# A Swin block on one core: 128 units written out, and the order of work inside a unit changed

### What does this kernel compute?

```python
h = layernorm(x, norm1_g, norm1_b)
hw = windows(roll(h, -3, -3))                       # 2048 windows of 49 tokens
q, k, v = split_heads(hw @ qkv_w + qkv_b)           # 16 heads of 8 channels
attn = softmax(q * 8 ** -0.5 @ k.T + rel_bias + shift_mask)
x = x + unroll(merge_heads(attn @ v) @ proj_w + proj_b)
m = gelu(layernorm(x, norm2_g, norm2_b) @ fc1_w + fc1_b)   # 128 -> 512
out = x + m @ fc2_w + fc2_b                                # 512 -> 128
```

### What does the change do?

The loops are gone: `UNITS` is 128 and `TURNS` is 1, so that each engine's program has all 128 units one after another and every wait is on a constant. The loads and stores on the DMA queue are written out in the same way. Inside a unit, the order changes. VectorE does the residual of group 1 behind the maxima and the turn back instead of ahead of them. Its second-norm moments stand behind the maxima of group 2, and only the statistics stay in group 1. GpSimd normalises the second norm in three pieces, signals twice, and does group 2's division ahead of the reciprocal deviation and group 3's in the midst of the normalising. The three transposes of the second half, `Tb`, move into group 0 of the next unit, ScalarE evicts them ahead of that group's exponentials, and `Tb` stands first in the bank rotation. Both halves of fc2 are split, so that a part of each lies ahead of the score maxima and the rest behind. In group 2 the wait for the evictions of Q and K stands behind the first part of fc2, and in group 0 the wait for `Tb` behind fc1's fourth chunk.

```diff
@@ -42,7 +42,9 @@
 SCALE = HD ** -0.5
 TOK = 2 * IMG
 BUFS = 4
-UNITS = 8
+PER_PAIR = 8
+BODY = 16
+UNITS = BODY * PER_PAIR
 UTOK = TOK * WS
 NWIN = 2 * IMG // WS
 GROUPS, ROWS = 4, 4
...
@@ -119,8 +121,8 @@
 
     hidden = [f"H{c}" for c in range(8)]
     front = ["T0a", "T0b", "Qa", "Qb", "Ka", "Kb", "Va", "Vb", "T1a", "T1b"]
-    unit = [*hidden, "Pa", "Pb", "Qa", "Qb", "Ka", "Kb", "Fa", "Va", "Vb", "T1a", "T1b", "Fb", "Ta", "Tb"]
-    back = [*((0, x) for x in hidden[:4]), (1, "Pa"), (1, "Pb"), *((0, x) for x in hidden[4:]), (0, "Fa"), (0, "Fb"),
+    unit = ["Tb", *hidden, "Pa", "Pb", "Qa", "Qb", "Ka", "Kb", "Fa", "Va", "Vb", "T1a", "T1b", "Fb", "Ta"]
+    back = [(0, "Tb"), *((0, x) for x in hidden[:4]), (1, "Pa"), (1, "Pb"), *((0, x) for x in hidden[4:]), (0, "Fa"), (0, "Fb"),
             (1, "Ta"), (1, "Tb"), *((1, x) for x in hidden), (1, "Fa"), (1, "Fb")]
 
     def plan(uses):
...
@@ -311,12 +314,14 @@
         def rows_of(s, j):
 
 
-            base = s * (2 * IMG)
-            return ((base + (WS * j + SHIFT), 0, WS - SHIFT), (base + (WS * j + WS) % IMG, WS - SHIFT, SHIFT))
+            pair, unit = divmod(j, PER_PAIR)
+            base = s * (BODY * 2 * IMG)
+            return ((base + (pair * 2 * IMG + WS * unit + SHIFT), 0, WS - SHIFT),
+                    (base + (pair * 2 * IMG + (WS * unit + WS) % IMG), WS - SHIFT, SHIFT))
 
         def in_range(row, n):
 
-            return row if isinstance(row, int) else row.with_bounds(min_val=0, max_val=NS * 2 * IMG - n)
+            return row if isinstance(row, int) else row.with_bounds(min_val=0, max_val=PAIRS * 2 * IMG - n)
 
         def addresses(sp, s, units):
 
...
@@ -395,29 +400,21 @@
                         bias_max32[first:first + N, PAIR * r:PAIR * r + PAIR].rearrange("q (e k) -> q e k", e=2),
                         scratch[1].rearrange("(r p e) q k -> p r q e k", p=2, e=2)[b, r]).then_inc(bias_in, 16)
             for j in range(UNITS):
-                wait_apart(sp, *read_count(0, (j, "Pb")))
-                load(sp, rows_of(*divmod(j + 3, UNITS)), j + 3)
+                sp.wait_ge(*read_count(0, (j, "Pb")))
+                load(sp, rows_of(0, (j + 3) % UNITS), j + 3)
                 if j >= 2:
-                    wait_apart(sp, *read_count(0, (j, "Fb")))
+                    sp.wait_ge(*read_count(0, (j, "Fb")))
                     store(sp, rows_of(0, j - 2), j - 2)
-            with sp.Fori(1, NS) as s:
-
-                past, rows = addresses(sp, s - 1, (6, 7)), addresses(sp, s, range(UNITS))
-                ahead = addresses(sp, (s + 1) & (NS - 1), (0, 1, 2))
-                for j in range(UNITS):
-                    wait_apart(sp, *read_count(s, (j, "Pb")))
-                    load(sp, rows[j + 3] if j < UNITS - 3 else ahead[j + 3 - UNITS], j + 3)
-                    wait_apart(sp, *read_count(s, (j, "Fb")))
-                    store(sp, rows[j - 2] if j >= 2 else past[j + 6], j + 2)
             for j in range(2):
                 sp.wait_ge(*read_count(0, ("back", j, "Fb")))
-                store(sp, rows_of(NS - 1, j + 6), j + 2)
+                store(sp, rows_of(TURNS - 1, UNITS - 2 + j), j + 2)
             for j in range(BUFS):
-                sp.wait_ge(y_out[j], STORED + 2 * MOVED * NS)
-                sp.wait_ge(x_in[j], MOVED * (2 * NS + 1 if j < BUFS - 1 else 2 * NS))
+                sp.wait_ge(y_out[j], STORED + 2 * MOVED * PAIRS)
+                sp.wait_ge(x_in[j], MOVED * (2 * PAIRS + 1 if j < BUFS - 1 else 2 * PAIRS))
 
         @block.gpsimd
         def _(pool):
+            pool.memset(xn2[:], 0.0).then_inc(normed[1], 1)
             pool.memset(minus_half[:], -0.5).then_inc(consts_set, 1)
             pool.wait_ge(consts_set, 1)
 
...
@@ -442,7 +439,7 @@
                 for t in slots:
                     last = pool.tensor_scalar(dst[:, t, :], src[:, t, :], moments[i][:, t, 0:1], rstd[i][:, t:t + 1],
                                               ALU.subtract, ALU.mult)
-                if slots[-1] == WS - 1:
+                if slots[-1] == WS - 1 or i == 1 and slots[-1] == HALVES[0] - 1:
                     last.then_inc(normed[i], 1)
 
             def add_proj_bias(j, n):
...
@@ -451,7 +448,7 @@
                                    ALU.add).then_inc(x_biased, 1)
 
             def add_fc2_bias(j, n):
-                pool.wait_ge(normed[1], n)
+                pool.wait_ge(normed[1], 2 * n + 1)
                 pool.tensor_tensor(X2[j][:], X2[j][:], bfc2[:].unsqueeze(1).to_broadcast([TOK, WS, C]),
                                    ALU.add).then_inc(x2_biased, 1)
 
...
@@ -476,15 +473,18 @@
                     divide_heads(group + 1)
                     normalise(0, X[nxt], xn1, n1, range(3, WS))
                     add_proj_bias(nxt, n1)
+                    divide_heads(group + 2)
                     inverse_deviation(1, n2)
-                    divide_heads(group + 2)
-                    normalise(1, X2[past], xn2, n2, range(WS))
+                    normalise(1, X2[past], xn2, n2, range(HALVES[0]))
+                    normalise(1, X2[past], xn2, n2, range(HALVES[0], HALVES[0] + 1))
                     divide_heads(group + 3)
+                    normalise(1, X2[past], xn2, n2, range(HALVES[0] + 1, WS))
                     add_fc2_bias(past, n2)
             divide_heads(LAST)
-            inverse_deviation(1, NS * UNITS + 1)
-            normalise(1, X2[BUFS - 1], xn2, NS * UNITS + 1, range(WS))
-            add_fc2_bias(BUFS - 1, NS * UNITS + 1)
+            inverse_deviation(1, TURNS * UNITS + 1)
+            normalise(1, X2[BUFS - 1], xn2, TURNS * UNITS + 1, range(HALVES[0]))
+            normalise(1, X2[BUFS - 1], xn2, TURNS * UNITS + 1, range(HALVES[0], WS))
+            add_fc2_bias(BUFS - 1, TURNS * UNITS + 1)
 
         @block.scalar
         def _(act):
...
@@ -560,10 +560,12 @@
             v_out(0, ("front", "Vb"), 1, 0)
             norm1_out(0, ("front", "T1a"), 0)
             norm1_out(0, ("front", "T1b"), 1)
-            with act.Fori(0, NS) as s:
+            for s in range(TURNS):
                 for j in range(UNITS):
                     odd = (j + 1) % 2
                     for g in range(GROUPS):
+                        if g == 0:
+                            norm2_out(s, (j, "Tb"), 1)
                         probabilities(g, s * UG + (4 * j + g))
                         if g == 0:
                             for c in range(8):
...
@@ -580,7 +582,7 @@
                             norm1_out(s, (j, "T1a"), 0)
                             norm1_out(s, (j, "T1b"), 1)
                             norm2_out(s, (j, "Ta"), 0)
-                            norm2_out(s, (j, "Tb"), 1)
+            norm2_out(0, ("back", 0, "Tb"), 1)
             for c in range(8):
                 hidden(0, ("back", 0, f"H{c}"), c)
             norm2_out(0, ("back", 1, "Ta"), 0)
...
@@ -643,11 +645,14 @@
             last.then_inc(bias_ready, 1)
             dve.wait_ge(bias_ready, 1)
 
-            def layernorm_stats(i, src, n):
+            def layernorm_stats(i, src):
 
                 for t in range(WS):
                     last = dve.bn_stats(stats[i][:, t, :], src[:, t, :])
                 last.then_inc(stats_done[i], 1)
+
+            def layernorm_moments(i, n):
+
                 wait_apart(dve, stats_done[i], n)
                 for t in range(WS):
                     last = dve.bn_aggr(moments[i][:, t, :], stats[i][:, t, :])
...
@@ -748,15 +755,17 @@
                         shift_rows((g + 1) % GROUPS, group + 1)
                         turn_heads(group)
                         invert_sums(group)
-                        if g == 1:
-                            residual(s, (j,), past, u4 + (j - 1), s * (2 * MOVED) + (STORED + MOVED * ((j - 1) // BUFS)))
                         maxima((g + 2) % GROUPS, group + 2)
+                        if g == 2:
+                            layernorm_moments(1, u4 + (j + 1))
                         turn_back((g - 1) % GROUPS, group, oT[(j if g else j - 1) % 2])
                         if g == 0:
-                            dve.wait_ge(x_in[nxt], s * (2 * MOVED) + MOVED * (1 + (j + 2) // BUFS))
-                            layernorm_stats(0, X[nxt], u4 + (j + 3))
+                            dve.wait_ge(x_in[nxt], s * (UNITS // BUFS * MOVED) + MOVED * (1 + (j + 2) // BUFS))
+                            layernorm_stats(0, X[nxt])
+                            layernorm_moments(0, u4 + (j + 3))
                         if g == 1:
-                            layernorm_stats(1, X2[past], u4 + (j + 1))
+                            residual(s, (j,), past, u4 + (j - 1), s * (UNITS // BUFS * MOVED) + (STORED + MOVED * ((j - 1) // BUFS)))
+                            layernorm_stats(1, X2[past])
                         if g == 2:
                             dve.wait_ge(x2_biased, u4 + (j + 1))
                             mlp_out(s, (j,), 0, older)
...
@@ -808,14 +818,13 @@
```

(105 more changed lines are left out.)

### What did one profiled run look like?

How to read it: one execution, slowest core, us unless ns; L and a number is a source line. 1 busy time by engine, 2 the same in 40 slices (tenths; PEclk the granted TensorE clock), 3 DMA queues, 4 the chain that set the end, 5 groups by cost and what they waited for, 6 DMA issues and landing times.

```text
span 4554.3 us, 211911 instructions
## 1 busy us (share of the span) xinstructions
PE 4201.6 (92%) x88985; PEld 3155.2 (69%) x88985; DVE 3761.9 (83%) x8676; ACT 3025.4 (66%) x4390; POOL 2701.0 (59%) x3362
## 2 busy tenths in 40 slices
PE   3999999999999999999999999999999999999998
PEld 0676777777777776776777677676776777677676
DVE  2788888888888888888888888888888888888886
ACT  0676666667667666666667667666766766666665
POOL 0655656656566565665665665665665656566565
PEclk9999999999999999999999999999999999999999
DMA  2010110111010110110101101101101101011011
GB/s 55 13 28 25 28 28 25 27 28 26 26 28 26 26 28 25 28 27 25 28 25 28 28 24 28 28 24 28 28 24 28 27 25 27 26 28 27 25 28 27
DMA packets 50785, 123.17 MB, mean 27 GB/s; under 512 B 19195, under 2 KB 20315, under 8 KB 49451
## 3 DMA queue, kind: packets, MB, share of 16 engines
q1 hardware_dynamic: 45586, 107.88, 9.1%
q10 hardware_dynamic: 4234, 1.22, 0.1%
HBM read 57.36 MB, written 51.69 MB: 24 GB/s over the span
## 4 chain that ended last, share of the span: by engine, by line
PE 77%; issue 10%; DVE 7%; ACT 4%; ACTq 1%; POOL 0%; DMA 0%; DVEq 0%; POOLq 0%
PE GB L920 19%; PE GB L912 12%; PE AT L878 9%; PE GB L823 8%; DVE probs L663 6%; PE GB L833 5%; PE PV L892 5%; PE GB L903 4%; PE AT L855 4%; PE AT L874 3%; PE AT L866 3%; ACT L548 3%; PE GB L816 2%; ACT gT L548 1%; ACTq L492 1%
## 5 line engine op out<-in xcount | busy, mean ns | idle before, releaser
L443 POOL TENSOR_SCALAR xn<-X,moments,rstd 112x128 f32<-112x128 f32 x1813 | 1413.3, 794 | 27.7 <-POOL rstd L436 27.7
L541 ACT ACTIVATE probs<-probs 113x784 f32<-113x784 f32 x1024 | 877.7, 857 | 576.4 <-DVE probs L663 564.2
L663 DVE TENSOR_TENSOR probs<-AT,bias 113x784 f32<-113x784 f32 x1024 | 948.5, 967 | 340.2 <-PE AT L878 335.5
L672 DVE TENSOR_REDUCE mneg<-AT 113x16 bf16<-113x784 f32 x1028 | 945.2, 961 | 210.4 <-PE AT L866 182.5
L428 POOL TENSOR_TENSOR divided<-by_query,inv 128x112 f32<-128x112 f32 x1026 | 367.8, 379 | 1050.2 <-DVE inv L699 1050.2
L920 PE MATMUL GB<-w,gT 128*112 128x128 f32 x7280 | 863.1, 276 | 8.9 <-issue 3.0
L912 PE MATMUL GB<-h2T,w 128*128 128x448 f32 (+1 forms) x2080 | 799.5, 521 | 43.9 <-ACT gT L548 28.6
L920 PEld LDWEIGHTS GB<-w,gT 128*112 128x112 f32 x7280 | 809.9, 177 | 35.4 <-issue 23.7
L436 POOL TENSOR_TENSOR rstd<-vareps,minus_half 112x7 f32<-112x7 f32 x259 | 388.8, 1501 | 744.8 <-DVE vareps L656 731.1
L548 ACT ACTIVATE gT<-GB,bias 128x448 f32<-128x448 f32 (+1 forms) x1040 | 578.3, 586 | 73.2 <-PE GB L912 51.9
L912 PEld LDWEIGHTS GB<-h2T,w 128*128 128x128 f32 x2080 | 373.8, 193 | 326.8 <-ACT gT L548 124.3
(11 more groups left out here) (62 smaller groups left out, 5170.8 us busy)
## 6 DMA issues: line engine op xcount, KB each, us to landing
X<-in_x SPq DMA_DIRECT2D x262, 112.0 KB
out_dram<-X SPq DMA_DIRECT2D x256, 112.0 KB
X<-in_x SPq DMA_DIRECT2D x262, 84.0 KB
out_dram<-X SPq DMA_DIRECT2D x256, 84.0 KB
first_hot<-k_hot SPq DMA_DIRECT2D x2, 1200.5 KB
vb<-k_hot SPq DMA_DIRECT2D x2, 384.5 KB
w<-in_L_conv_fc_w ACTq DMA_DIRECT2D x2, 256.0 KB
bias_scratch<-vb SPq DMA_DIRECT2D x2, 150.1 KB, 2.8
```

Source lines behind the costliest of these rows:

```text
L443: last = pool.tensor_scalar(dst[:, t, :], src[:, t, :], moments[i][:, t, 0:1], rstd[i][:, t:t + 1], ALU.subtract, ALU.mult)
L541: nc.scalar.activation(tile, tile, ACT.Exp).then_inc(probs_ready, 1)
L663: dve.tensor_tensor(probs[g % 2][0:ROWS_USED, strips, cols].rearrange("p r (w c) -> p r w c", c=PAIR), AT[0:ROWS_USED, strips, cols].rearr ...
L672: dve.tensor_reduce(mneg[g % 2][:, 2 * p:2 * p + 2, 0:2 * GW], AT[0:ROWS_USED, 2 * p:2 * p + 2, 0:SLOT].rearrange("p r (a k) -> p r a k", ...
```

### What were the times without the change?

| | |
|---|---|
| median of 3 runs | 4553.94 us (4552.43 to 4554.36) |
| profiled execution | 4556.24 us, span 4554.3 us |
| TensorE (PE) busy | 4201.6 us, 92% of the span |
| VectorE (DVE) busy | 3761.9 us, 83% |
| ScalarE (ACT) busy | 3025.4 us, 66% |
| GpSimd (POOL) busy | 2701.0 us, 59% |
| chain that ended last | PE 77%, issue 10%, DVE 7%, ACT 4% |
| instructions | 211911 |
| DMA queue q8, instructions | 12.34 MB |
| idle of PE in one ordinary unit ahead of the scores of group 2 | 0.38 us, ended by the maxima (mneg) |
| the same ahead of group 3 | 0.37 us |
| the same ahead of the score maxima in group 3 | 0.38 us, ended by probs |
| the same inside fc1 | 0.36 us, ended by the first GELU |
| one eviction of a second-norm transpose | 0.62 us |
| second-norm transposes, 7 | 0.84 us |

### What was expected?

The prediction took the kernel to be bound by in-order TensorE, busy 92% of the span. It summed 4553.9 + 233 (128 units at +1.82 us) - 76 (loop turns) = 4711 us and predicted 4700 us, range 4590 to 4780 us.

### What happened to the run time?

Slower: a run takes 3.4% more time than it did.

The changed kernel takes 4707.51 us (median of 4 runs, 4704.82 to 4711.37) against 4553.18 us for the kernel before in the same rounds: a ratio of 1.0341, with a 95% interval of 1.0323 to 1.0359. It is slower by 154 us. The forecast was 4700 us and its sum 4711 us, but two of its terms were off by some 65 us each and cancelled, as the experiments show.

What follows compares the result with a forecast made beforehand.

Steps and rivals of the forecast that it cites:

- the residual's new place: Residual behind maxima and turn back: Qb, needing Pa's bank, waits about 2.4 us in every unit.
- a wait of 2.4 us: TensorE at Qb, ready at 2340.35, until the residual's first half is read by 2342.7; new in every unit.
- 0.38 us of idle that went: Ahead of group 2's scores: 0.38 us a unit saved since the maxima come earlier.
- 0.41 us of idle of a weight load: At the projections: TensorE said to wait 0.41 us for the residual already in the kernel before.
- 15 turns at 5.0 us: Loop turns: writing out 128 units removes 15 turns of about 5.0 us each, 76 us gained.
- longer programs cost fetching time: Written-out program: instructions are fetched in either form, so no new cost was expected.
- the GELU that comes later: Group 0: second transpose's eviction delays ScalarE's first GELU about 0.9 us; TensorE waits, +0.55 us after partial hiding.
- waits that go in groups 2 and 3: 0.37 us ahead of group 3's scores and 0.38 us behind the window transposes, covered by fc2, go.
- The strongest case against: VectorE, without group 1's second moments, runs ahead and mostly hides Qb's wait: about 4440 us; chance of faster 0.2.

### Why the prediction came out right, and which of its steps did not

**The main cause of the slower result is the residual's new place, and that was predicted.** The step was: the shared PSUM banks rotate by three, so the second half of the Q projection needs the bank of the head projection that the residual reads, and TensorE, which works in order, has to stand until VectorE has gone through the maxima and the turn back. With the residual alone put back ahead of the maxima the changed kernel takes 4385.15 us instead of 4707.51 us; with the residual alone moved, the kernel before takes 4904.05 us instead of 4552.63 us; and with the residual placed between the maxima and the turn back the time is 4608.04 us. In the profile it is one row: 128 waits of the projections for the residual, 272.5 us in all, where these projections had 3.6 us of idle in all before.

**The idle was about right in the sum, and its second cost was missing.** The sum took a wait of 2.4 us less 0.38 us of idle that went, 2.02 us a unit or 259 us. The wait was 2.12 us, since the residual starts 2.20 us behind the maxima's start and not 1.86 + 0.59 = 2.45 us: the turn back starts before the recorded end of the maxima, and the residual before that of the turn back. The growth of the group with the wait, where no slow clock followed, was 1.93 us (9.67 against 7.74 us), 247 us in 128 units. The forecast also read 0.41 us of idle of a weight load in the kernel before as a wait of TensorE for the residual; the matrix products of Q and K ran through there in 3.20 us. What the forecast did not hold is the slow clock behind the wait: in 51 of 128 units the stretch behind it ran at a granted clock of 0.70 instead of 1.00 on the mean and took 1.61 us longer, 51 x 1.61 = 82 us. The two together are 329 us, and putting the residual back gained 322 us. The row of the kernel before that tells of this was not used: behind the two idles of about 2 us at a loop turn, four fc1 products took 2.61 us instead of 1.74 us.

**Writing the program out was worth nearly twice its forecast.** The step was 15 turns at 5.0 us, 76 us. The kernel only written out takes 4408.34 us, 144 us less than before. The turns give about 83 us of that, near their forecast. The remaining 61 us are in the ordinary units, 33.07 us instead of 33.55 us. Where an engine goes through several waits in a row, it got on about 0.1 us sooner in the written-out program (0.30 us from the maxima to group 3's scores where there were 0.39), and between VectorE and TensorE this lies on the path; another wait was as long as before (0.38 us of idle ahead of group 3's score maxima in both). Whether it is the constants in the waits was not tried apart. The forecast read the ordinary units as untouched by the loops, and credited 0.38 us of idle ahead of group 2's scores to the maxima's earlier start; in the kernel only written out, group 1 was shorter by 0.26 us without any move. That longer programs cost fetching time was rightly ruled out: 11.67 MB of instructions moved against 12.34 MB.

**The small terms inside the unit were right in sum, but not one by one.** Forecast were +0.55 us for the GELU that comes later, as the second half of the transposes is evicted ahead of the exponentials, and -0.37 and -0.38 us for waits that go in groups 2 and 3: -0.20 us a unit, 26 us gained. The changed kernel with the residual put back is 23 us faster than the one only written out. The wait for the first GELU grew from 0.50 to 0.88 us, 0.38 us where 0.55 were forecast. Group 2 became shorter by 0.17 us where 0.37 were forecast: its idle went, but splitting fc2 in two, which the sum put at nothing, costs TensorE time (3.68 us for group 2's products of fc2 in one piece, 3.87 us in two). That the sum came out is luck. The moves were not tried one by one, so their shares are read from the timeline alone.

**So the sum was near for a reason of luck as well.** Forecast: +259 - 76 - 26 = +157 us. Measured by the runs, each step from one kernel to the next: +322 - 144 - 23 = +155 us. The cost was 63 us too small and the gain 68 us too small. The strongest case against, that VectorE would run ahead and hide the wait, did not come: in its new place the residual follows the maxima of scores that TensorE itself makes just before Qa (in one unit these scores end at 2343.26 us, the maxima start at 2343.31 us and the residual at 2345.51 us), so VectorE can't do it earlier.

### What carries over to other kernels?

Before a reader of a PSUM bank is moved down an engine's order, follow the rotation: find which later product takes that bank, and count the moved reader's new start against it; with TensorE working in order and 92% busy, each unit paid 1.93 of the 2.12 us here. The Trainium skill, Trainium Kernel Development and Optimization, section "Best Practices", warns that tiling speeds up the products but not the evacuation of PSUM; here the waits for an eviction that came late cost 272.5 us. Add to an idle of about 2 us what the products behind it lose at a slow clock, 1.61 us each time it happened here, which was in 51 of 128 units in the changed kernel; and time a written-out loop alone, since its gain (144 us) can hide a loss beside it.

### What was not expected of the hardware?

- An idle of TensorE of 2.12 us was followed by a lower granted clock in 51 of 128 units of the changed kernel and in 78 of 128 of the kernel before with the residual alone moved, and one of 1.70 us in 19 of 128 with the residual between the maxima and the turn back; the stretch behind it took 5.71 us instead of 4.10 us.
- Several waits in a row ended about 0.1 us later in the loop, where their values depend on the loop's register, than written out with constants (0.39 us against 0.30 us from the end of the maxima to the scores), while another wait took as long in both. Which part of that is the register and which the loop wasn't tried.
- A loop turn of 8 units cost about 83 / 15 = 5.5 us, though the written-out program moved nearly as many bytes of instructions (11.67 MB against 12.34 MB). Two idles of TensorE, 2.10 us and 1.98 us, for which the profile shows no releaser, are most of it, and the products behind them at a lower granted clock (0.60 on the mean from 2326.14 to 2330.37 us) about 1.5 us: values in 1.53 us instead of 0.88 us and four fc1 products in 2.61 us instead of 1.74 us. What the two idles wait for stays open.
